# The last six block convolutions as pairs of groups on 64-row tiles of TensorE

### What does this kernel compute?

```python
ms = mean(x * x, axis=1)                           # x: (4, 128, 128, 512) float32
y = x * rsqrt(ms + 1e-6) * g_norm
ab = einsum('oc,bcft->boft', w_in, y) + b_in       # 512 output channels
y = ab[:, :256] * sigmoid(ab[:, 256:])
y = conv(y, w_dw, 3x3, depthwise, 256 channels) + b_dw
y = silu(y)
out = x + einsum('co,boft->bcft', w_out, y) + b_out
```

### What does the change do?

`conv_two(m, g)` computes groups `g` and `g + 1` of a row pair together. Each of the 12 products of a group is split into partitions 0 to 63 and 64 to 127 of its contraction, each half a matmul on a row tile of 64. In the first round (`swap` 0) group `g` uses the lower half of the rows and group `g + 1` the upper half, alternating matmul by matmul and each writing its own bank; in the second round the halves change places and add to the same two banks. Between the rounds TensorE waits on a new semaphore, `half_done`, until the last matmuls of the first round have ended. Both groups' results come at the end of the second round. The six convolutions are three such calls of 48 half-contraction matmuls each, where there were 24 matmuls for two groups.

```diff
+            def conv_two(m, g):
+
+                n = G * m + g
+                pe.wait_ge(yb_lo_ready, m + 2)
+                pe.wait_ge(*((zb_ready, n + 2 - G) if n + 1 >= ROTATE + G else (y1_ready, rows_to(FRONTS - 1))))
+                todo = [(dp, dj, w, v) for dp in range(2) for dj in range(2)
+                        for w, v in ((block_lo, yb_hi), (block_hi, yb_hi), (block_hi, yb_lo))]
+                for swap in range(2):
+                    if swap:
+                        pe.wait_ge(half_done, n - ROTATE)
+                    for i, (dp, dj, w, v) in enumerate(todo):
+                        for k in range(2):
+                            part = 64 * (swap ^ k)
+                            last = nc.tensor.matmul(conv_bank(n + k), w[part:part + 64, g + k, dp, dj, :],
+                                                    v[part:part + 64, (m + dp) % BLOCK_SLOTS, g + k, dj:dj + TB],
+                                                    start=swap == 0 and i == 0, stop=swap == 1 and i == len(todo) - 1)
+                            if i == len(todo) - 1:
+                                last.then_inc(blk_ready if swap else half_done, 1)
+
...
-            conv(PAIRS - 2, 2)
-            conv(PAIRS - 2, 3)
-            conv(PAIRS - 1, 0)
-            conv(PAIRS - 1, 1)
-            conv(PAIRS - 1, 2)
-            conv(PAIRS - 1, 3)
+            conv_two(PAIRS - 2, 2)
+            conv_two(PAIRS - 1, 0)
+            conv_two(PAIRS - 1, 2)
```

More of the change, by code:

```diff
@@ L195, in conv_block @@
         first_done, tap_done, z1_ready = sem("first_done"), sem("tap_done"), sem("z1_ready")
+        half_done = sem("half_done")
         wout_ready = sem("wout_ready")
```

### Where does the old version spend its time?

The page is one execution under the profiler, slowest core; times in us unless marked ns, Lnnn a source line. Parts: engine busy times, 40 slices in busy tenths (PEclk is TensorE's granted clock), DMA queues, the critical chain, the costliest instruction groups (busy, mean ns, idle before and its releaser), DMA issues.

```text
span 527.4 us, 8749 instructions; the slowest of 8 cores (520.9 to 527.4 us)
## 1 busy us (share of the span) xinstructions
PE 497.8 (94%) x2970; PEld 412.0 (78%) x2970; DVE 477.4 (91%) x490; ACT 422.9 (80%) x495; POOL 418.4 (79%) x201
## 2 busy tenths in 40 slices
PE   3867789999999999999999999999999999999997
PEld 3334678888888888888888888878877888888893
DVE  3577989999999999999999999989999899999993
ACT  2566798888988888888988888879887888888761
POOL 2358768988888889998898889799887979888630
PEclk9998899999999999999999999999999999999999
DMA  6154457776766677774566667887778567444444
GB/s 172 41 149 101 113 147 175 200 184 159 166 180 173 182 188 174 199 190 124 181 190 169 189 180 181 156 173 166 185 172 190 163 177 186 127 144 130 121 121 159
DMA packets 61735, 85.41 MB, mean 162 GB/s; under 512 B 15356, under 2 KB 48764, under 8 KB 61692
## 3 DMA queue, kind: packets, MB, share of 16 engines
q1 hardware_dynamic: 61692, 84.87, 62.6%
HBM read 33.73 MB, written 16.90 MB: 96 GB/s over the span
## 4 chain that ended last, share of the span: by engine, by line
PE 70%; POOL 11%; issue 4%; ACT 3%; DVE 0%; ACTq 0%; POOLq 0%
PE p_blk L882 27%; PE p_b L801 13%; PE p_a L801 12%; PE p_o L907 7%; PE p_o L910 7%; PE p_blk L814 2%; POOL xn L348 2%; POOL z_lo L379 2%; POOL xn_lo L355 2%; POOL yb_lo L363 2%; POOL s_lo L371 2%; ACT z_hi L516 2%; PE p_a L882 1%; ACT sig L451 1%; PE p_b L882 1%
## 5 line engine op out<-in xcount | busy, mean ns | idle before, releaser
L716 DVE SCALAR_TENSOR_TENSOR p_tap<-y,wdw,p_tap 128x1024 f32<-128x1024 f32 (+1 forms) x240 | 290.4, 1216 | 7.3 <-ACT p_tap L486 1.5
L882 PE MATMUL p_blk<-yb_hi,block_lo 128*128 128x256 f32 x488 | 138.4, 284 | 6.9 <-DVE ms_row L671 3.8
L882 PE MATMUL p_blk<-yb_hi,block_hi 128*128 128x256 f32 x488 | 137.7, 282 | 0.0
L882 PE MATMUL p_blk<-yb_lo,block_hi 128*128 128x256 f32 x488 | 137.5, 282 | 0.0
L379 POOL TENSOR_TENSOR z_lo<-z,z_hi 128x1024 fp32r<-128x1024 f32 x30 | 72.3, 2408 | 40.4 <-ACT z_hi L516 40.4
L882 PEld LDWEIGHTS p_blk<-yb_hi,block_lo 128*128 128x128 f32 x488 | 92.3, 189 | 14.9 <-issue 9.8
L443 ACT ACTIVATE sig<-p_b,bin_half 128x1024 f32<-128x1024 f32 (+1 forms) x66 | 72.6, 1100 | 35.4 <-PE p_b L801 35.4
L882 PEld LDWEIGHTS p_blk<-yb_hi,block_hi 128*128 128x128 f32 x488 | 92.4, 189 | 4.9
L882 PEld LDWEIGHTS p_blk<-yb_lo,block_hi 128*128 128x128 f32 x488 | 92.5, 190 | 0.0
L348 POOL TENSOR_TENSOR xn<-xr,rinv_b 128x1024 f32<-128x1024 f32 x30 | 72.4, 2413 | 20.3 <-DMA rinv_b<-rinv_dram 20.0
L363 POOL TENSOR_TENSOR yb_lo<-yb,yb_hi 128x1024 fp32r<-128x1024 f32 x33 | 72.9, 2208 | 15.0 <-ACT yb_hi L463 15.0
(11 more groups left out here) (115 smaller groups left out, 915.6 us busy)
## 6 DMA issues: line engine op xcount, KB each, us to landing
yb<-y SPq DMA_DIRECT2D x132, 128.0 KB, 3.2
xr<-x SPq DMA_DIRECT2D x32, 512.0 KB, 5.0
z<-zb SPq DMA_DIRECT2D x128, 128.0 KB, 3.4
rinv_b<-rinv_dram SPq DMA_DIRECT2D x31, 512.0 KB, 5.8
out<-xr SPq DMA_DIRECT2D x28, 512.0 KB, 3.6
out<-xr SPq DMA_DIRECT2D x8, 256.0 KB, 3.1
ms_sb<-ms_row SPq DMA_DIRECT2D x31, 4.0 KB
rinv_dram<-rinv SPq DMA_DIRECT2D x31, 4.0 KB, 2.8
```

Source lines behind the costliest of these rows:

```text
L716: last = nc.vector.scalar_tensor_tensor(out=after[:, r:r + n, :], in0=y1[:, at:at + n, kw:kw + T], scalar=wdw[:, kh * KW + kw:kh * KW + kw ...
L882: last = nc.tensor.matmul(conv_bank(n), w[:, g, dp, dj, :], v[:, (m + dp) % BLOCK_SLOTS, g, dj:dj + TB], start=i == 0, stop=i == len(todo) ...
```

### What were the times without the change?

| | before |
|---|---|
| time, median of 3 | 528.62 us (528.22 to 529.14) |
| the profiled execution, its span on the slowest core (7) | 527.4 us |
| spans of the eight cores | 520.9 to 527.4 us |
| PE busy | 497.8 us (94%), 2970 matmuls |
| DVE / ACT / POOL busy | 477.4 / 422.9 / 418.4 us |
| chain that ended last: share of PE | 70% |

### Did it help?

About level: a run takes 0.4% more time than it did.

| | before | after |
|---|---|---|
| time, median of 8 runs | 528.1 us (526.31 to 529.2) | 529.59 us (528.95 to 532.59) |
| ratio | | 1.004 (95% interval 1.0021 to 1.006) |
| the profiled execution's time | | 529.22 us |
| its span on the slowest core | 527.4 us | 527.4 us |
| PE busy, matmuls | 497.8 us, 2970 | 498.5 us, 3042 |

The account below looks back on a forecast made before the run. TensorE, never idle from 497 to 524 us and alone on the chain of waits, was taken as the bound. Matmuls nil, swaps 0.9 us, tile ways 0.3 us, late eviction nothing: +1.2 to +1.4 us, giving 530.0 us, range 528.5 to 536.5.

Parts of the forecast that it names:

- into and out of the tiles: Around the six convolutions: start 0.1 us late and next matmul 0.1 us longer, as around the sums of squares; 0.3 us.
- the sum of the matmuls is nil: Six convolutions, 8.6 us on TensorE: 144 half matmuls in simultaneous pairs cost what 72 whole ones did; no change.
- the stops cost most: Three swaps each wait for TensorE's last matmuls: drain, semaphore and unhidden weight load, estimated 0.3 us each, 0.9 us in all.
- the late delivery costs nothing: Last eviction one Silu later, about 0.4 us, but moves of z end at 517.3 us, needed at 521.2 us: nothing.
- Halves running one after the other: Rival: weight loads or issue of 144 matmuls miss 0.06 us each in the convolutions; up to +8.6 us, 537 us.
- The gain that tiles might have brought by hiding small gaps: Rival in the convolutions: 0.011 us gained in each of 72 pairs, swaps cheaper than thought; 528.3 us or a little under.

### Why was the prediction right, and where one step of it missed?

**The main cause.** Splitting the contraction saves no time on TensorE, because two halves side by side last as long as one whole matmul, and TensorE, which before worked without a break to its last matmul, now stops three times, on `half_done`, for its own results. The tail, the stretch from the second output projection of row pair 60 to the last residual add, went from 22.74 to 24.37 us, 1.63 us longer, and the median time from 528.1 to 529.59 us. Three variants of the kernel lead in steps from the change back to the kernel before. The split of z means that ScalarE and GpSimd cut z of row pair 61 into its high and low parts for the output projection:

| part | how measured | us |
|---|---|---|
| three stops for the own last matmuls | change with z split early (24.22) less the same without exchange and stop, where a group takes the same half of its contraction twice (23.17) | 1.05 |
| into and out of the tiles | tiles without exchange and stop (23.17) less whole matmuls in the same order, z split early too (22.77) | 0.40 |
| the late split of z | change (24.37) less change with z split early (24.22) | 0.15 |
| alternating two banks | whole matmuls in pairs, z split early (22.77) less kernel before (22.74) | 0.03 |

These are steps of one chain, so they add up to 1.63 us by construction. That the first is rightly put down to the stops is shown by two more runs, below; and what the late split costs depends on what else delays TensorE.

**Right: the sum of the matmuls is nil.** It was forecast that pairs of halves would run at the pace of whole matmuls, 0.12 us per product, judged from column tiles elsewhere in the trace. They do: both halves start within 0.02 us of each other, a pair every 0.12 us. The Trainium skill, "TensorE: Matmul & The Clock Gate", Part 3 (Packing small matmuls), has matmuls on different row groups run concurrently, with starts some 4 ns apart. The same page, Why this matters for your kernels, has a single matmul of 32 rows take as long as one of 128, and recommends packing where the contraction is shorter than 128. The trace agrees for halves of 64 rows, with starts 0 to 20 ns apart in the changed kernel. Here the contraction was full, and was cut in two only to be packed.

**Right: the stops cost most.** Forecast were 0.3 us each, from a drain of 0.28 instead of 0.12 us, a semaphore and an unhidden weight load. Measured were 0.35 us each: 0.25 us longer to the next start, and 0.10 us more behind it. How the 0.35 us divide between drain, semaphore and weight load, no run shows. With two of the three stops taken away by computing the first rounds of two pairs before their second rounds, the tail lost 0.71 us, and no gap was left at the exchange. With whole matmuls, z split early and a stop in the middle of each pair, it was 1.01 us longer than in the kernel before, without any tile. So the stop is the cost, not the exchange of tiles. The kernel stops because both halves of a group add to one bank from different row tiles. The Trainium skill, "TensorEngine Tiling (Array Packing)", Gotcha 1 (PSUM Pressure), says that different row tiles cannot access one PSUM bank at the same time and that software must ensure the synchronization; no run here tried it without.

**Right, a little small: into and out of the tiles.** Forecast were 0.3 us, from the late starts around the sums of squares; measured were 0.40 us for both ways. The Trainium skill, "TensorEngine Tiling (Array Packing)", Key Properties, states that a change of tiling mode drains TensorE; the gaps of 0.09 us in and 0.08 us out, each with 0.10 us behind it, fit this.

**Wrong: that the late delivery costs nothing.** Both groups of a pair now end together, and the prediction put that at nothing. It followed the results of the last row pair only to their DMAs and to the projection that needs them, with slack from 517.3 to 521.2 us, and there it held (517.07 us after). It missed another user of the same ScalarE queue: the split of z of row pair 61 stands behind the eviction of the first group of row pair 63, and GpSimd's `z_lo` and an output projection hang on it, with only 0.9 us to spare. With whole matmuls merely alternating between two groups, this wait and its restart alone came to 0.56 us. In the change it costs only 0.15 us, 0.04 us of wait and the restart behind it. The likely reason is that two later delays of TensorE, the stop in the last pair and the way out of the tiles, give `z_lo` time; no run takes away these two alone. That the missed term stayed small is luck, as no reason of the prediction kept it so.

**The rivals.** Halves running one after the other, up to 8.6 us more, did not occur: with the tiles but neither exchange nor stop, and z split early, the ratio to the kernel before was 1.0005 (0.9995 to 1.0016) and the tail 0.43 us longer. The gain that tiles might have brought by hiding small gaps, 0.8 us, did not come either: their pace is the 0.12 us of whole matmuls.

The forecast was 530.0 us, 1.2 to 1.4 us over a time before of 528.62 us, the median of three executions. Measured were 529.59 us, 1.49 us over 528.1 us, the median of eight, and 1.63 us in the tail. So the rise was somewhat larger than forecast: the stops by 0.15 us, the ways in and out by 0.1 us, and the late split by 0.15 us. That the two times lie so close is in part luck, as the time before came out 0.5 us lower with more executions.

### What carries over to other kernels?

A full contraction that is cut in two to fill 64-row tiles streams the same columns in the same time, 0.12 us for a pair of halves as for a whole matmul, and adds the ways in and out. A wait of TensorE for its own last result costs about a third of a microsecond here, tiles or not; if an exchange is needed, put other work between the two rounds: where this was done, no gap was left. When results that came one by one come in pairs, look at everything that stands behind their evictions in the evicting engine's queue, not only at what uses the results.

### What did the runs show of the hardware that was not expected?

- After each stop and each way in or out of the tiles the first matmul is recorded 0.10 us longer (0.38 instead of 0.28 us on 256 columns, 0.50 instead of 0.40 us on 512), and the one behind it starts 0.10 us late. So a gap costs more than its own length: nearly a third of a stop's 0.35 us lies behind the gap.
- Row tiles do not keep step. With tiles but neither exchange nor stop, the halves in `p_b` are issued after those in `p_a`, yet start 0.04 us before them by 503.14 us, and 0.08 us before them by 508.84 us; timeline of PE, core 0:

```profile
503.02 0.28 PE L899 MATMUL p_b<-yb_hi,block_hi 64*128 64x256 f32 x1
503.06 0.28 PE L899 MATMUL p_a<-yb_hi,block_hi 64*128 64x256 f32 x1
503.14 0.28 PE L899 MATMUL p_b<-yb_lo,block_hi 64*128 64x256 f32 x1
503.18 0.28 PE L899 MATMUL p_a<-yb_lo,block_hi 64*128 64x256 f32 x1
```

  The Trainium skill, "TensorE: Matmul & The Clock Gate", Part 3, The mechanism, has matmuls start and end in program order. Starts in this trace do not, and the measurement decides. The recorded ends are modelled and settle nothing; to signal each tile's last matmul separately, as the changed kernel does, is the safer way.
- In the profiled execution of the changed kernel the granted clock was 0.84 on core 7 from 522 to 524 us, so part of that stretch ran at the lower of the two levels, 1.2 GHz. Up to there it was 1.00, at 2.4 GHz, and from 516 us on TensorE was busy without a break. Cores 4 to 7 took about 0.27 us more for the last matmuls. In no other profiled execution do the last matmuls take longer, so it is not part of what the change costs. Windows of PE, core 7 (us; PE busy, instructions; granted clock; DMA share; GB/s):

```profile
520.00:522.00 2.00, 2.00 (x6) 1.00 0.06 23
522.00:524.00 2.00, 2.00 (x5) 0.84 0.75 304
```
